# VectorE's silu(gate) times up: behind the first, or behind the second quarter of a step's mixer work

**Profiler page.** How to read it: one execution, slowest core, us unless ns; L and a number is a source line. 1 busy time by engine, 2 the same in 40 slices (tenths; PEclk the granted TensorE clock), 3 DMA queues, 4 the chain that set the end, 5 groups by cost and what they waited for, 6 DMA issues and landing times.

```text
span 665.4 us, 14421 instructions
## 1 busy us (share of the span) xinstructions
PE 591.7 (89%) x3610; PEld 511.6 (77%) x3611; DVE 519.5 (78%) x1165; ACT 402.9 (61%) x901; POOL 386.0 (58%) x352
## 2 busy tenths in 40 slices
PE   1967898989989897989999999999999999999970
PEld 1967787877768685878888889888888878787860
DVE  7769678787978778797888878787888788989535
ACT  3778476475546474565766666666757566564642
POOL 2476767723868768555665656733334344858660
PEclk9999999999989999999999999999999999999995
DMA  8991321211212221111212112211111421555546
GB/s 198 330 261 53 84 66 55 65 37 34 62 58 59 66 55 55 48 53 42 63 45 54 55 49 58 62 34 32 40 32 41 154 72 53 159 157 167 167 148 189
DMA packets 69044, 58.42 MB, mean 88 GB/s; under 512 B 10400, under 2 KB 59680, under 8 KB 68992
## 3 DMA queue, kind: packets, MB, share of 16 engines
q1 hardware_dynamic: 59840, 38.64, 21.7%
q0 software_dynamic: 9152, 19.13, 8.8%
HBM read 33.48 MB, written 24.26 MB: 87 GB/s over the span
## 4 chain that ended last, share of the span: by engine, by line
PE 66%; DVE 21%; issue 5%; ACT 4%; DMA 2%; SPq 0%; DVEq 0%; POOL 0%; ACTq 0%; POOLq 0%
PE bank L1616 14%; PE bank L1432 12%; PE bank L1434 11%; PE bank L1433 11%; PE bank L1606 7%; DVE acc_gates L1248 5%; PE bank L1545 4%; DVE work L1385 2%; DVE vpad L1255 2%; PE bank L1450 2%; PE bank L1575 2%; PE bank L1441 2%; DVE chl L1278 2%; ACT xn L689 1%; ACT work L867 1%
## 5 line engine op out<-in xcount | busy, mean ns | idle before, releaser
L642 POOL DMA_INDIRECT y_tok<-work,to_row x142 | 165.6, 1166 | 167.7 <-ACT work L843 142.8
L603 POOL DMA_INDIRECT sorted_x<-xn,rows x128 | 138.3, 1081 | 49.1 <-issue 38.1
L1248 DVE SCALAR_TENSOR_TENSOR acc_gates<-vpad,params,acc_gates 128x512 f32<-128x512 f32 (+1 forms) x192 | 155.9, 812 | 1.8
L1616 PE MATMUL bank<-dn_w,hid_t 128*128 x1136 | 151.2, 276 | 1.0 <-ACT work L843 0.7
L1616 PEld LDWEIGHTS bank<-dn_w,hid_t 128*128 128x128 f32 x1136 | 138.9, 193 | 1.6 <-issue 1.4
L1432 PE MATMUL bank<-gu_w,xhl 128*128 x284 | 127.2, 448 | 7.3 <-ACT work L867 4.2
L874 ACT ACTIVATE hid_t<-bank 128x512 f32<-128x512 f32 x142 | 84.6, 596 | 79.1 <-PE bank L1606 77.8
L1385 DVE TENSOR_TENSOR work<-work,bank 128x512 f32<-128x512 f32 x142 | 97.3, 685 | 29.8 <-PE bank L1434 16.4
L1434 PE MATMUL bank<-gu_w,xhl 128*128 x284 | 113.4, 399 | 0.0
L1433 PE MATMUL bank<-gu_w,xhl 128*128 x284 | 112.4, 396 | 0.0
L1323 DVE TENSOR_TENSOR xhl<-bank,xhl 128x128 fp32r<-128x128 f32 x142 | 40.7, 287 | 73.3 <-ACT xhl L834 72.8
(11 more groups left out here) (162 smaller groups left out, 910.8 us busy)
## 6 DMA issues: line engine op xcount, KB each, us to landing
work<-sorted_x SPq DMA_DIRECT2D x142, 66.5 KB, 1.9
y<-y_tok SPq DMA_DIRECT2D x12, 512.0 KB, 6.0
xn<-in_L_attn_x_dram SPq DMA_DIRECT2D x8, 512.0 KB, 6.8
y<-in_L_attn_x_dram SPq DMA_DIRECT2D x16, 256.0 KB, 3.3
out_dram<-y SPq DMA_DIRECT2D x12, 256.0 KB, 2.3
y_tok<-work,to_row POOLq DMA_INDIRECT x142
gu_w<-in_L_ffn_Wg_dram SPq DMA_DIRECT2D x8, 256.0 KB, 6.9
gu_w<-in_L_ffn_Wu_dram SPq DMA_DIRECT2D x8, 256.0 KB, 6.5
```

Source lines behind the costliest of these rows:

```text
L603: pool.indirect_dma_start(sorted_x[part_of(b)], bass.IndirectOffsetOnAxis(ap=rows[:, k, t:t + 1], axis=0), records[:, t, :], None).then_in ...
L642: pool.indirect_dma_start(y_tok[0 if t < PT0[1] else 1], bass.IndirectOffsetOnAxis(ap=to_row[:, t:t + 1], axis=0), y_ring[:, t % RING * D: ...
L1248: V.scalar_tensor_tensor(out=a, in0=vpad[:, c, k:k + T], scalar=dww_c[:, c * K + k:c * K + k + 1], in1=a, op0=ALU.mult, op1=ALU.add).then_ ...
L1616: last = mm(banks[YP][:, 0:D], hid_t[:, par, n * P:(n + 1) * P], dn_w[:, bass.ds(w + n * D, D)], start=(n == 0), stop=(n == HB - 1))
```

**Timings so far.**

- time, median of 3 runs: 668.37 us
- profiled execution: its time, its span: 667.49 us, 665.4 us
- TensorE matmul busy: 591.7 us (89%)
- VectorE busy: 519.5 us (78%)
- ScalarE busy: 402.9 us (61%)
- GpSimd busy: 386.0 us (58%)
- the chain that ended last: TensorE, VectorE, ScalarE: 66%, 21%, 4%
- L1385, the multiply: 142 times, 685 ns each

**Task.**

```python
xn = _layernorm(x, axis=-1)
s = _L0_attn_ref(xn, ...)                     # the mixer:
    u = norm(xn) @ in_w + in_b; g, v = split(u)
    v = causal_dwconv(v, 7 taps) + ssm(v)     # ssm: a decaying scan over time, then @ mix_w
    y = sigmoid(g) * v @ out_w + out_b;  s = xn + y
g = _silu(_L0_ffn_ref(xn, ...))               # the experts:
    top_vals, top_idx = top_k(flat_x @ Wr, 2)
    h = silu(flat_x @ Wg[e]) * (flat_x @ Wu[e])
    eo = h @ Wd[e] * DEPTH_SCALE              # weighed by the softmax of top_vals, summed
x = x + s * g
```

**Modification.** In VectorE's `expert_step` the call `beside(1)` moves from behind the multiply (and `find_weight`) to ahead of it. Nothing else changes.

```diff
                 beside(0)
                 if quad:
                     find_row(nxt, slot)
+                beside(1)
                 if not ends or i < TILES:
                     h = silu_h[:, k % 2, :]
                     dve.wait_ge(s_fs, i + 1)
...
                 if quad:
                     find_weight(nxt, slot)
-                beside(1)
                 beside(2)
                 beside(3)
```

**Effect.** New time over old: 0.9832, so faster.

The changed kernel takes 657.18 us, median of 5 runs (656.47 to 658.16), against 668.37 us before (666.94 to 670.54): ratio 0.9832, 95% interval 0.9811 to 0.9854. That is 11.2 us less, where 2.8 had been forecast; the forecast range ended at 662.8.

What follows compares the result with a forecast made beforehand. TensorE was taken as the bound: full from 320 us, so early gains are kept to the end. Five waits for state_lo, each about 0.55 us shorter, gave 668.4 - 2.8 = 665.6 us, range 662.8 to 669.2 us.

Steps and rivals of the forecast that it cites:

- the steady part, from 320 us on, gains nothing: From 320 us TensorE is busy without a gap; swapping z_lo with one multiply there gains and loses nothing.
- the gain comes from mix waiting less for state_lo: Early iterations: TensorE waits five times, 8.3 us in all, for state_lo; mix starts about 0.55 us earlier each time.
- the new wait of the up product would be covered: Sixth iteration: up, started at 258.75, waits until about 260.85, while TensorE would have stood waiting for state_lo anyway.
- Five such waits give 2.75 us: Early iterations: five TensorE waits for state_lo, each about 0.55 us shorter, give the whole gain of 2.75 us.
- Steps with routing in the slots 1, 5 and 9 ... come out about even: Steps with routing in these slots swap a wait for x_lo against a wait for up, with about no net gain.
- The forecast's way to the other side: Seven pieces of slots 5 and 9 delay up about 0.8 us each, uncovered: about 671 us; chance of over 0.2% slower 0.16.

**Why the forecast had the way right and the size wrong.**

The change puts routing work that VectorE does beside the experts ahead of its multiply of silu(gate) by up, instead of behind it. Eight steps, k = 0 to 7, make an iteration; `mix`, TensorE's mixer product in the step k = 4, waits for `state_lo`, the last VectorE piece of the step k = 3, and a routing piece stands ahead of that. The forecast was 665.6 us, measured were 657.18.

- **That the steady part, from 320 us on, gains nothing** held: TensorE is busy 80.00 of 80.00 us before and after, and the lead of 9.8 us that it has in the eighth iteration is 10.0 at the last tile.
- **That the gain comes from mix waiting less for state_lo** held. With the multiply left alone and only the routing piece put behind state_lo, the kernel took 656.29 us: the wait, not the multiply, is what counts.
- **That the new wait of the up product would be covered** held on the whole: up now waits 14.7 us for the multiply between 75 and 320 us, and the time still fell.
- **"Five such waits give 2.75 us"** is a mis-sized term. It took VectorE's gap in the step k = 3, 0.65 us less some change, as the same everywhere. With that slot alone moved the kernel took 661.86 us, 6.75 less than before. In the example chosen, the sixth iteration, state_lo came 2.13 us earlier, counted from find_row's last start: 0.73 us with the gap, and 1.39 us behind the start of a conversion that had stretched from 0.27 to 1.56 us beside a GpSimd operation and that the forecast counted as place_last's own length. The sixth iteration as a whole got 4.9 us shorter, half of the lead of 9.8; the fifth 0.1.
- **"Steps with routing in the slots 1, 5 and 9 ... come out about even"** is the step that failed, and it failed for slot 5, which lies in the step k = 1. In the third and sixth iterations ScalarE computes late routing weights and loads a table of 1.28 us twice; silu is late, and VectorE stood 1.22 us before the multiply of k = 1. The changed order runs the routing piece place_first in that time. With only the routing of k = 1 moved the kernel took 661.42 us, 7.2 less; with all but k = 1 and k = 3 moved, 666.36 us, 2.2 less. With the loads taken out instead (a copy in place of the late sigmoid, which leaves the weights wrong), the old order took 662.51 us and the new one 657.60: the change was worth 4.9 us where there was nothing to hide.
- **Not in the forecast at all** was the granted clock. In the sixth iteration, where TensorE had been busy 0.83 us in 3 us, it averaged 0.55 in the 3 us that followed, and the work from mix to the next x turn took 5.82 us instead of 4.11; in the fourth iteration it averaged 0.57 over 4 us. In the changed kernel's trace it averages 1.00 from 75 to 320 us. Two stretches of 4 us at 0.57 cost 3.4 us at most: that is an estimate from these two averages. A long wait was not always followed by a fall: after a wait of 2.7 us (1.27 us busy in 4 us) the changed kernel's clock stayed at 1.00. What decides it stays open.

So the main cause of the 11.2 us is that VectorE no longer stands idle ahead of its multiply while routing work that TensorE's mix is waiting for lies behind it. Over the iterations 2 to 7 its way from the step k = 0's split of x to the end of state_lo shrank from 107.6 to 98.7 us, and the idle time in it, in gaps over 0.1 us, from 10.0 to 2.7. Those 8.9 us and the clock's share are more than the 10.0 us by which the last tile came earlier; part came back in new waits, as where VectorE met GpSimd in another operation: the first instruction of a quad took 1.61 us just ahead of the third iteration, before 0.34.

That the gain is the clock's alone is ruled out by whole executions. The kernel before ran 23 times beside the experiments, at granted clocks, averaged over the execution, from 0.972 (672.81 us) to 0.983 (666.27 to 667.29 us); the changed kernel at 0.985 took 657.38 and 658.16 us. A line through the 23 gives 0.55 us for each 0.001 of clock, so from 0.980, their median, to the changed kernel's 0.987 about 3.8 us, an estimate that takes in what else goes with a lower clock; the other 7.4 us or so are not the clock's. How these divide between idle time and meetings with GpSimd was not settled by a run of its own, since every edit that moved VectorE moved both.

The forecast's way to the other side, that the multiply behind 2 to 3 us of routing would hold up products which no later wait covered, cost about 0.8 to 1 us in single steps (the step k = 1 of the fourth iteration grew from 3.27 to 4.04 us, k = 2 of the fifth from 3.90 to 4.86), and was won back in the step k = 4 of the same iteration, which shrank from 8.51 to 6.21 and from 8.39 to 7.14 us.

**What to carry to other kernels.**

An in-order engine that stands before a wait with independent work behind it is worth a list of all its waits, with times and longest, and not one example: the view of VectorE's waits showed 16 waits of the multiply for silu, 11.5 us in all and up to 1.2 us long, before anything was changed; 8 of them, 6.4 us, lay in the stretch where TensorE waited too. Move the work that others wait for ahead, or the work that nobody waits for behind; here the second did as well (656.29 us against 657.18, with intervals that overlap). And before a step's length is taken from a timeline, compare each instruction with its usual length.

**What the runs showed of the hardware.**

- Some of VectorE's instructions stretched when they met GpSimd's one tensor_tensor per iteration, and ended with it: a conversion 1.56 us in the kernel before (0.27 after, where it met none), a comparison 1.98 us after (0.29 where it met none). The timeline of the changed kernel:

```profile
207.75 1.98 DVE L983 TENSOR_TENSOR y<-y 128x128 f32<-128x128 f32 x1
...
208.38 1.19 POOL L631 TENSOR_TENSOR xn<-xn,out_bias 128x512 f32<-128x512 f32 x1
```

  The Trainium skill (SBUF — State Buffer, "Who interferes with whom") says that a VectorE instruction with two SBUF inputs contends with a GpSimd instruction that reads SBUF, and that the pair of ports the two engines share is an exclusive lock. The comparison has two, and these rows agree in that the two end together, at 209.73 and 209.57 us; that VectorE's had begun 0.63 us ahead of GpSimd's, by the profile's starts, and was held all the same, is measured here. Not every meeting costs: an add with one of its inputs in a PSUM bank lay wholly inside that GpSimd operation in the kernel before, and took its usual 0.69 us:

```profile
118.54 1.18 POOL L631 TENSOR_TENSOR xn<-xn,out_bias 128x512 f32<-128x512 f32 x1 [1.63 <-POOLq L624]
118.74 0.69 DVE L1262 TENSOR_TENSOR acc_gates<-acc_gates,bank 128x512 f32<-128x512 f32 x1 [0.28 <-PE bank L1434]
```

- A switch of ScalarE's table took 1.28 us, with silu starting 0.01 us behind it (246.70 + 1.28 = 247.98, start 247.99). The Trainium skill (ScalarE: Activation LUTs, "What ACT_TABLE_LOAD costs") has about 1.28 us for the load and 1.38 us for a drain; the load agrees, a drain does not show in these rows, and the measurement decides.
